# A four-layer graph network: node tiles of 128 nodes in place of 125

**Profiler page.** The page is one execution under the profiler, slowest core; times in us unless marked ns, Lnnn a source line. Parts: engine busy times, 40 slices in busy tenths (PEclk is TensorE's granted clock), DMA queues, the critical chain, the costliest instruction groups (busy, mean ns, idle before and its releaser), DMA issues. The chain is left out here.

```text
span 5073.7 us, 47807 instructions
## 1 busy us (share of the span) xinstructions
PE 2699.5 (53%) x8062; PEld 1815.8 (36%) x8063; DVE 2277.8 (45%) x4807; ACT 721.4 (14%) x1677; POOL 2692.4 (53%) x2716
## 2 busy tenths in 40 slices
PE   1247776565646655755552366665643333066664
PEld 1124443443224444434441233444533333034432
DVE  3711111455225555355555566666421111466665
ACT  1123333564110000200000000004520000000000
POOL 0257777000017777177772477770037777077774
PEclk9655556999876777867775667667865555576676
DMA  1034443554233333255554233330023222333332
GB/s 36 17 110 148 148 148 133 170 171 135 112 121 105 104 104 105 73 164 158 158 158 82 79 101 101 101 100 19 0 64 57 57 57 47 52 101 100 101 101 83
DMA packets 280475, 505.06 MB, mean 100 GB/s; under 512 B 67881, under 2 KB 172791, under 8 KB 276934
## 3 DMA queue, kind: packets, MB, share of 16 engines
q0 software_dynamic: 122592, 293.06, 20.9%
q1 hardware_dynamic: 141464, 202.54, 12.7%
q10 hardware_dynamic: 16384, 9.12, 1.1%
HBM read 396.49 MB, written 114.76 MB: 101 GB/s over the span
## 5 line engine op out<-in xcount | busy, mean ns | idle before, releaser
L1176 POOL DMA_INDIRECT c3rows<-s_table,c3idx x440 | 420.6, 956 | 389.8 <-DVE c3idx L1227 256.1
L1020 POOL DMA_INDIRECT g1msg<-rel_table,g1idx x440 | 417.9, 950 | 355.2 <-DVE g1idx L1128 221.5
L1020 POOL DMA_INDIRECT g2msg<-value_table,g2idx x440 | 455.4, 1035 | 257.9 <-DVE g2idx L1128 124.2
L1020 POOL DMA_INDIRECT g3msg<-wh_table,g3idx x440 | 455.0, 1034 | 254.7 <-DVE g3idx L1128 121.0
L1176 POOL DMA_INDIRECT c2rows<-key_table,c2idx x440 | 419.8, 954 | 224.3 <-issue 120.6
L962 POOL DMA_INDIRECT by_src<-msg,idx x440 | 434.0, 986 | 145.0 <-issue 124.7
L932 PE MATMUL pE<-table,oht 125*128 x880 | 419.5, 624 | 147.3 <-ACT msg L945 122.4
L1071 PE MATMUL g2pM<-g2msg,g2oh 128*125 128x264 f32 x880 | 372.3, 594 | 220.8 <-DVE acc L1099 212.6
L1071 PE MATMUL g3pM<-g3msg,g3oh 128*125 128x264 f32 x880 | 370.4, 590 | 221.2 <-DVE acc L1099 213.5
L1071 PE MATMUL g1pM<-g1msg,g1oh 128*125 128x256 f32 x880 | 336.3, 555 | 242.2 <-DMA g1msg<-rel_table,g1idx 164.6
L1071 PEld LDWEIGHTS g2pM<-g2msg,g2oh 128*125 128x125 f32 x880 | 235.1, 286 | 350.2 <-DVE acc L1099 274.6
(11 more groups left out here) (336 smaller groups left out, 3819.6 us busy)
## 6 DMA issues: line engine op xcount, KB each, us to landing
g0msg<-by_src SPq DMA_DIRECT2D x88, 660.0 KB
bl<-ldst_seq SPq DMA_DIRECT2D x88, 312.5 KB
c2bl<-ldst_seq SPq DMA_DIRECT2D x88, 312.5 KB
c3bl<-ldst_seq SPq DMA_DIRECT2D x88, 312.5 KB
rel_table<-ry SPq DMA_DIRECT2D x26, 1000.0 KB
by_src<-msg,idx POOLq DMA_INDIRECT x440, 3.3
g1msg<-rel_table,g1idx POOLq DMA_INDIRECT x440
c2rows<-key_table,c2idx POOLq DMA_INDIRECT x440, 4.0
```

Source lines behind the costliest of these rows:

```text
L1020: nc.gpsimd.indirect_dma_start(msg[:, q, i, 0:D], None, table_of, bass.IndirectOffsetOnAxis(ap=idx[:, q, i:i + 1], axis=0)).then_inc(fille ...
L1176: nc.gpsimd.indirect_dma_start(rows[:, q, i, :], None, table_of, bass.IndirectOffsetOnAxis(ap=idx[:, q, i:i + 1], axis=0)).then_inc(gather ...
```

**Timings so far.**

- time, median of 3 runs: 5074.6 us (5070.64 to 5077.62)
- span of the profiled execution: 5073.7 us
- GpSimd (POOL) busy: 2692.4 us, 53%
- TensorE (PE) busy: 2699.5 us, 53%
- VectorE (DVE) busy: 2277.8 us, 45%
- ScalarE (ACT) busy: 721.4 us, 14%
- DMA, mean over the span: 100 GB/s

**Task.**

```python
h = relu(layernorm(x)); x = x + segment_sum(edge_weight[:, None] * (h @ W0)[dst], src)
h = relu(layernorm(x))
agg = segment_sum(h[src] * edge_weight[:, None], edge_type * N + dst)     # 8 relations
x = x + einsum('rnbi,rbio->nbo', agg, W1)                                 # 8 blocks of 32 x 32
h = relu(layernorm(x)); Q, K, V = h @ Wq, h @ Wk, h @ Wv                  # 8 heads of 32
w = segment_softmax(sum(Q[dst] * K[src]) * scale, dst)
a = layernorm(h + segment_sum(V[src] * w, dst) @ Wo + bo)
x = x + layernorm(a + gelu(a @ w1 + b1) @ w2 + b2)
h = relu(layernorm(x)); Wh = h @ W3
e = leaky_relu(s1[src] + s2[dst], 0.2)                                    # s1, s2 from Wh and a
x = x + segment_sum(segment_softmax(e, dst) * Wh[src], dst)
```

**Patch.** The node tile becomes 128 nodes. There are still 25 tiles, of which 24 are full (`NF`), and the last holds 53 nodes (`LAST`); the empty 26th stays. All tile loops, the 440 edge tiles and the number of instructions in them stay. The tiles, the table blocks, the broadcast of `bl`, the load of `x` and the store of the result now cover 128 partitions, and the last 53 rows of `x` and of the result get a DMA of their own. The 0/1 matrices get 128 columns in place of 125.

```diff
-NP = 125
-NT = N // NP
+NP = 128
+NT = -(-N // NP)
+NF = N // NP
+LAST = N - NF * NP
@@ constants_and_edges, SyncE
-                        sp.dma_start(X[:, 0:NT, :], x.rearrange("(t p) f -> p t f", p=NP)).then_inc(s_x, 16)
+                        sp.dma_start(X[:, 0:NF, :], x[0:NF * NP, :].rearrange("(t p) f -> p t f", p=NP)).then_inc(s_x, 16)
+                        sp.dma_start(X[0:LAST, NF, :], x[NF * NP:N, :]).then_inc(s_x, 16)
...
-                        sp.wait_ge(s_x, 16)
+                        sp.wait_ge(s_x, 32)
@@ constants_and_edges, VectorE
+                        go(v.memset(X[:, NF:NTP, :], 0.0))
                         v.memset(zero[:, D:MW], -1.0).then_inc(s_set, 1)
                         dve.wait_ge(s_set, 1)
-                        go(v.memset(X[:, NT, :], 0.0))
-                        dve.wait_ge(s_x, 16)
+                        dve.wait_ge(s_x, 32)
...
-                            go(v.tensor_scalar(b[:, :], f[:, :], 1.0 / NP, -(NP // 2) / NP, ALU.mult, ALU.add))
+                            go(v.tensor_scalar(b[:, :], f[:, :], 1.0 / NP, -(NP - 1) / 2 / NP, ALU.mult, ALU.add))
@@ last_layer_out, SyncE
                             sp.wait_ge(s_a, i + 1)
-                            sp.dma_start(out[a * NP:b * NP, :].rearrange("(t p) f -> p t f", p=NP), X[:, a:b, :]).then_inc(s_o, 16)
-                        sp.wait_ge(s_o, 16 * len(cuts))
+                            full = min(b, NF)
+                            sp.dma_start(out[a * NP:full * NP, :].rearrange("(t p) f -> p t f", p=NP), X[:, a:full, :]
+                                         ).then_inc(s_o, 16)
+                        sp.dma_start(out[NF * NP:N, :], X[0:LAST, NF, :]).then_inc(s_o, 16)
+                        sp.wait_ge(s_o, 16 * (len(cuts) + 1))
```

More of the change, by code:

```diff
@@ L44 @@
 MW = D + H
-assert ET == ITER * G * NG and N == NT * NP
+assert ET == ITER * G * NG and NT == NF + 1
 class Link:
@@ L616, in _ @@
                         dve.wait_ge(s_ready, 1)
-                        go(v.tensor_scalar(work[:, :], srce[:, :], 1.0 / NP, -(NP // 2) / NP, ALU.mult, ALU.add))
+                        go(v.tensor_scalar(work[:, :], srce[:, :], 1.0 / NP, -(NP - 1) / 2 / NP, ALU.mult, ALU.add))
                         go(v.tensor_scalar(work[:, :], work[:, :], MAGIC, -MAGIC, ALU.add, ALU.add))
```

**Predicted.** Most of the span was taken as GpSimd's indirect DMA issue, left unchanged, with the gain where 125-partition transfers limit. Terms 65 + 9 + 19 + 15 + 10 - 3 = 115 us gave 4959 us, range 4925 to 4995.

**Effect.** The kernel now needs 3.0% less time.

With node tiles of 128 the kernel takes 4920.9 us (median of 4 runs, 4919.9 to 4923.5), against 5073.3 us (4 runs) for the kernel before on the same chip. The ratio is 0.970, with a 95% interval of 0.969 to 0.971. That is 152 us less.

The account below looks back on a forecast made before the run.

Parts of the forecast that it names:

- the cause: In layer1_in, the load of x and the last store, 125 rows go to five engines, 128 rows to sixteen; share 0.31 to 0.34.
- The stages in which GpSimd issues indirect DMAs keep their time: Edge stages, one indirect DMA per each of 440 edge tiles: time kept, less a few microseconds where the broadcast lands sooner.
- The feared delay of the row DMAs by broadcasts on all engines: Strongest way to a slower kernel: 2200 indirect DMAs each take 6% more, 165 us, giving 5124 us; slower had chance 0.03.
- layer1_in goes to TensorE's pace of 5.0 us for each tile and saves 65 us between its copies: In layer1_in, copies 7.6 us apart fall to TensorE's about 5.0 us once freed from the store; 25 tiles save 65 us.
- The last two stores end 9 us sooner: At the end of layer1_in, the last two table stores finish some 9 us sooner.
- The load of x gives 19 us and the last store 15: Load of x: 30.0 us wait becomes about 11, minus 19; last store: 15 of 24 us with idle engines go.
- Small waits give about 10 us: In the broadcasts and the other table stores, small waits shrink, giving about 10 us.
- Three more columns and partitions cost 2 to 3 us: Across the kernel, the wider tile's three extra columns and partitions add 2 to 3 us.

**Why the prediction was right in its mechanism and wrong in its size.**

**What made the kernel faster.** The forecast had the cause right: transfers over 125 partitions ran on five of the 16 DMA engines, and those over 128 run on all of them. The largest case is the store of the table blocks in layer1_in. It held that stage at 7.62 us for each tile with a DMA share of 0.31, which is five of 16, and the packet records show five packets in flight for 93% of the time. With tiles of 128 the pace is 3.93 us and the stage is 100.7 us shorter, two thirds of the 152 us. This was shown in both directions. With tiles of 125 and this store alone issued as 112 and 13 partitions, the kernel took 4977.7 us, 97.0 us less than before. With tiles of 128 and this store issued as 125 and 3, it took 5040.4 us, 119.5 us more than the change, and the share was 0.31 again. With parts of 119 and 9 the share was 0.44, seven of 16. The Trainium skill ("DMA: Bandwidth & Descriptors", section "Why a DMA increments its semaphore by 16 and not by 1") says that a transfer takes the largest number of engines up to 16 that divides the slowest dimension of both sides. By that rule 125 gives five, 119 seven, 112 and 128 sixteen, and the shares of 0.31 and 0.44 agree.

**"The stages in which GpSimd issues indirect DMAs keep their time": right.** Scores, softmax and edge sums changed by less than 1 us in stretches of 1523 and 1287 us. The issues stayed at 954 ns in the scores. The feared delay of the row DMAs by broadcasts on all engines didn't come: in the scatter an issue took 976 ns in place of 986. That and a first broadcast that landed sooner made the ordering and the scatter 7.4 us shorter. The forecast had priced that delay at 165 us, as 6% on each of 2200 indirect DMAs. The profile has six groups of 440 of them, so 2640, and only three of these groups run beside broadcasts. The same 6% on their 1320 DMAs of 1.25 us would be 99 us.

**"layer1_in goes to TensorE's pace of 5.0 us for each tile and saves 65 us between its copies": the step that failed.** TensorE does limit it, busy for 97.8 of 98.3 us. But its pace is 3.93 us, and the copies save 92.2 us (190.5 to 98.3). The 5.0 us came from TensorE's busy time in the kernel before, where it stood still behind the store and had a granted clock of 0.86, a mean of its two levels. Part of its products ran at the lower one: their longest took 1217 ns, their median 593. Fed without gaps it ran at 1.00, the 2.4 GHz level, and the products took 592 ns at the median and 697 ns at most. The slower products cost next to nothing while the store held the stage, as TensorE was idle for 67 of the 190.5 us. But they swelled the busy time that the forecast read as the next limit. Busy time of an engine that idles in between is no measure of its pace once it doesn't. The runs agree: with tiles of 128 the clock was 0.84 with the store issued as 125 and 3 partitions, 0.93 as 119 and 9, and 1.00 as 128, and with tiles of 125 it was 1.00 as 112 and 13. This one term is 27 of the 37 us by which the sum fell short.

**"The last two stores end 9 us sooner": right.** From the last copy to the first gather of g1 it was 18.8 us, and is 10.4 now.

**"The load of x gives 19 us and the last store 15": right in size.** They gave 16.4 and 14.4 us. Both stretches moved 111 to 117 GB/s before; the load now moves 270 and the last store 210. With tiles of 125 and every transfer over them issued as 112 and 13 partitions, they gave 12.2 and 14.1 us, so these gains too come from how the transfers are dealt out and not from the width of the tile.

**"Small waits give about 10 us": too low.** They gave about 21: 7.4 in the ordering and scatter, 1.8 in g1 and layer2_in, and 11.7 in layer3_in. There ScalarE had waited 18.7 us for the stores of `wh`, and it waits 1.8 us now. That the number of engines is the cause in layer3_in is read from the traces and isn't shown by a run of its own. Splitting these small stores costs more than it gives: at a width of 128, four stores for each tile in place of two made layer3_in 24 us longer (85.9 us), and with tiles of 125 and all transfers split it took 82.5 us, more than the 73.6 before.

**"Three more columns and partitions cost 2 to 3 us": too high.** No stretch became more than 0.8 us longer in sum, though small costs may hide under the gains of the same stretch. The 0/1 matrices of five edge tiles, 640 columns in place of 625, take VectorE 816 ns in place of 800, but in stages that wait for GpSimd.

**Was the tile's width needed at all?** For two thirds of the gain it wasn't: with tiles of 125, the store of the table blocks alone in parts of 112 and 13 partitions gave 97 us. With tiles of 125 and all transfers split in this way the kernel took 4947.4 us, so 127 of the 152 us come without it. Of the missing 26 us, 21 are the price of twice the stores in layer3_in, and 4 lie in the load of x. In two parts the load has the same number of 1 KB packets, but they took 0.071 us at the median, against 0.046 in one part of 128 with the 53 rows beside it. Why they are slower stays open.

**What to carry to other kernels.**

Where a stretch shows a DMA share that is flat at a simple fraction of 16 (0.31 is five, 0.44 is seven), look at how many partitions its transfer has. Going from 125 to 128 partitions was worth 152 of 5073 us here. Cutting one large transfer at a multiple of 16 gave 97 us of it without a change of tiles, and cutting all of them 127. Small ones are better left whole where their queue is short of time, as each further issue took 0.5 us of it. When a wait is to be removed, take the pace of the next limit from products at the full clock, not from an average that contains the wait's lower clock.

**What the runs showed of the hardware that was not expected.**

- A second, small transfer beside a large one costs the engines more than its rows. With 26 rows of 8 KB on the fullest engine a tile took 8.37 us (0.322 us for each row), with 18 rows 6.26 us (0.348), and with 25 rows in a single transfer 7.62 us (0.305). With 112 and 13 partitions the DMA share was 0.76 at 247 GB/s, against 0.62 at 256 GB/s for one transfer of 128. The packet records place the extra time in longer packets of 8 KB: over 0.35 us took 39% of them with 112 and 13 partitions, 12% with 119 and 9, 6.8% with 125 and 3, 0.7% with 125 alone and none with 128 alone. Why they are longer no run shows.
- The issue of the transfer for the last 53 rows of x occupied SyncE's queue for 4.68 us, and that for the last 53 rows of the result for 1.33 us, while the issue of the 128-partition load beside it took 0.46 us. It need not be the 53 rows: in the kernel before, the small transfer issued right behind the load of x occupied the queue for 22.99 us. What sets this time no run shows. The queue in the kernel before, and then after:

```profile
57.59 0.36 SPq L416 DMA_DIRECT2D X<-in_x  x1
58.00 22.99 SPq L417 DMA_DIRECT2D dst_seq<-padseq  x1
```

```profile
57.74 0.46 SPq L418 DMA_DIRECT2D X<-in_x  x1
58.25 4.68 SPq L419 DMA_DIRECT2D X<-in_x  x1
```

- The granted clock of TensorE in one stage rose as the wait for the store shrank: 0.84, 0.86, 0.93, 1.00 and 1.00 for paces of 8.37, 7.62, 6.26, 4.03 and 3.93 us.
